# A decoder layer in three overlapped stages: second expert product two blocks behind the first, masks first, third norm applied by ScalarE

## The edit

The second product of a block is issued two blocks behind the first product instead of one, with three `hidden` buffers instead of two, and the last two second products of a tile close together. The blocks are dealt out anew over the steps of a turn, and block 0's first product stands before the weighted sums of the first half instead of after them. VectorE does the four masks of a half before the first row maximum, and its gatings in that step stand between the second and third maximum and after the fourth. The third norm is applied by ScalarE as an activation with scale and bias, the bias `-mean * rstd` being made by VectorE; VectorE did all four parts of it before.

```diff
-        hidden = [sb(f"hidden{n}", [P, TOK]) for n in range(2)]
+        hidden = [sb(f"hidden{n}", [P, TOK]) for n in range(3)]
...
-        FILL = [("half0", "ret", 2),
-                ("half1", "scores", 2), ("half1", "sims", 2), ("half1", "probs", 1), ("half1", "ret", 1),
+        FILL = [("half0", "probs", 2), ("half0", "ret", 2),
+                ("half1", "scores", 2), ("half1", "sims", 1), ("half1", "probs", 1),
                 ("joint", "begin", 1), ("joint", "inverse", 1), ("joint", "project", 1),
                 ("joint", "variance", 1), ("joint", "late", 1), ("joint", "after", 1),
-                ("half0", "scores", 1), ("half0", "sims", 1)]
+                ("half0", "scores", 2)]
...
                 if k >= 1:
                     hidden_of(f, k)
-                    from_experts(f, k - 1)
+                if k >= 2:
+                    from_experts(f, k - 2)
...
-                mm(Y[:, :], vals_sb[:, k, :], hidden[k % 2][:, :],
+                mm(Y[:, :], vals_sb[:, k, :], hidden[k % 3][:, :],
...
                     if g is not None and h == 0:
+                        from_experts(g, BLOCKS - 2)
                         from_experts(g, BLOCKS - 1)
...
+                    if f is not None and h == 0:
+                        hidden_of(f, 0)
                     fill(part_, "probs")
...
-                    if f is not None and h == 0:
-                        hidden_of(f, 0)
                     fill(part_, "ret")
...
                     if g is not None and h == 0:
                         root(2, g)
+                        act.wait_ge(shift_set, g + 1)
+                        act.wait_ge(stored, 16 * g + 16)
+                        for c in range(PAIRS):
+                            run(out_tok[:, c, :], h_tok[2][:, c, :], ACT.Identity, scale=rstd[2][:, c:c + 1],
+                                bias=shift_out[:, c:c + 1]).then_inc(out_set, 1)
...
-                if k >= 2:
-                    dve.wait_ge(pe_y, 16 * f + k - 1)
-                v.scalar_tensor_tensor(out=hidden[k % 2][:, :], in0=HB[k % 2][:, :], scalar=0.0,
+                if k >= 3:
+                    dve.wait_ge(pe_y, 16 * f + k - 2)
+                v.scalar_tensor_tensor(out=hidden[k % 3][:, :], in0=HB[k % 2][:, :], scalar=0.0,
...
                     if a is not None:
-                        mask(h, 0)
-                        mask(h, 1)
+                        for r in range(QUADS):
+                            mask(h, r)
                         largest(h, 0)
-                        mask(h, 2)
                         largest(h, 1)
-                        mask(h, 3)
+                    mine = tile_at(part_, "scores", f, g)
+                    blocks = list(blocks_at(part_, "scores"))
+                    if mine is not None:
+                        gate_block(mine, blocks[0])
+                    if a is not None:
                         largest(h, 2)
-                    fill(part_, "scores")
-                    if a is not None:
                         largest(h, 3)
+                    if mine is not None:
+                        gate_block(mine, blocks[1])
...
                     if g is not None and h == 0:
-                        dve.wait_ge(stored, 16 * g + 16)
-                        norm_apply(2, g, out_tok, out_set)
+                        dve.wait_ge(mo_set[2], 4 * g + 4)
+                        dve.wait_ge(rs_set[2], g + 1)
+                        v.scalar_tensor_tensor(out=shift_out[:, :], in0=moments[2][:, :, 0:1].rearrange("p c o -> p (c o)"),
+                                               scalar=-1.0, in1=rstd[2][:, :], op0=ALU.mult,
+                                               op1=ALU.mult).then_inc(shift_set, 1)
```

More of the change, by code:

```diff
@@ L148, in decoder_layer @@
         spare = sb("spare", [P, 1])
+        shift_out = sb("shift_out", [P, PAIRS])
         A = [ps("attn0"), ps("attn1")]
@@ L198, in decoder_layer @@
         stored = sem("stored")
+        shift_set = sem("shift_set")
         block = stack.enter_context(nc.Block())
@@ L246, in tile_at @@
         def tile_at(part_, step, f, g):
-            return g if part_ == "joint" or (part_, step) in (("half0", "scores"), ("half0", "sims")) else f
+            return g if part_ == "joint" or (part_, step) == ("half0", "scores") else f
         @block.sync
@@ L838, in turn @@
                         dve.wait_ge(x2c_set, g + 1)
+                        after(dve, out_set, 4 * g)
                         v.tensor_tensor(h_tok[2][:, :, :], toks(HB[0]), x2c_tok[:, :, :], ALU.add).then_inc(h_set[2], 1)
```

## What the kernel has to compute

```python
# x, ctx: (128, 64, 128)
x = layernorm(x + attn(x))                 # 16 heads of 8, causal softmax
x = layernorm(x + retention(x, ctx))       # 16 heads, xpos turns, decay mask, head norm, silu gate
x = layernorm(x + experts(x))

def experts(x):                            # 32 experts of 64 hidden units
    gates = sigmoid(x @ expert_sel.T)
    gate_full = gates kept at their 4 largest, 0 elsewhere
    scores = relu(einsum('nd,edf->nef', xt, keys)) * gate_full[:, :, None]
    return einsum('nef,efv->nv', scores, values)
```

## Where the time went without the edit

| | |
|---|---|
| time, median of 3 runs | 1102.32 us (1095.64 to 1103.77) |
| time of the profiled execution | 1105.83 us |
| its span | 1104.0 us |
| TensorE matmuls busy | 902.0 us (82%) |
| VectorE busy | 759.0 us (69%) |
| ScalarE busy | 371.1 us (34%) |
| GpSimd busy | 347.4 us (31%) |
| mean granted TensorE clock | 0.933 |
| chain that ended last | PE 53%, DVE 26%, issue 11%, ACT 5% |

### One profiled run, no edit

How to read it: one execution, slowest core, us unless ns; L and a number is a source line. 1 busy time by engine, 2 the same in 40 slices (tenths; PEclk the granted TensorE clock), 3 DMA queues, 4 the chain that set the end, 5 groups by cost and what they waited for, 6 DMA issues and landing times.

```text
span 1104.0 us, 26075 instructions
## 1 busy us (share of the span) xinstructions
PE 902.0 (82%) x10128; PEld 571.1 (52%) x10128; DVE 759.0 (69%) x1846; ACT 371.1 (34%) x787; POOL 347.4 (31%) x278
## 2 busy tenths in 40 slices
PE   3667698797979889797888879798888979887886
PEld 2445455454655555465555546465555546554543
DVE  2567677667686867767776786768687686776543
ACT  2334324234342333434242343334233343322110
POOL 4252415224141522414152432415152241413000
PEclk8677899898999999899999999899999999899988
DMA  4010614417062351707144170705325070713452
GB/s 163 1 30 11 150 26 104 91 29 164 4 140 49 87 106 29 163 10 152 31 110 82 42 150 27 165 0 131 62 76 117 29 164 0 157 26 85 81 124 50
DMA packets 59469, 88.81 MB, mean 80 GB/s; under 512 B 3376, under 2 KB 21936, under 8 KB 59184
## 3 DMA queue, kind: packets, MB, share of 16 engines
q1 hardware_dynamic: 59440, 88.41, 36.3%
HBM read 83.15 MB, written 5.24 MB: 80 GB/s over the span
## 4 chain that ended last, share of the span: by engine, by line
PE 53%; DVE 26%; issue 11%; ACT 5%; DMA 3%; DVEq 1%; SPq 1%; POOL 1%; ACTq 0%
PE expert_sum L387 15%; DVE probs L800 5%; DVE hidden L699 5%; DVE simT L824 4%; PE ret L329 3%; PE attn L329 3%; PE hid L373 2%; ACT probsT L628 2%; PE attn L357 2%; PE hid L375 2%; PE hid L374 2%; PE attn L344 2%; DMA gate_bc<-gate_rows 2%; DVE row_max L805 2%; PE attn L519 2%
## 5 line engine op out<-in xcount | busy, mean ns | idle before, releaser
L387 PE MATMUL expert_sum<-hidden,vals_sb 128*128 128x512 f32 x512 | 284.3, 638 | 89.3 <-DVE hidden L699 85.3
L699 DVE SCALAR_TENSOR_TENSOR hidden<-hid,gate_bc 128x512 f32<-128x512 f32 x256 | 171.2, 683 | 103.3 <-PE hid L375 97.4
L898 POOL TENSOR_TENSOR probs<-probs,row_max 128x512 f32<-128x512 f32 x128 | 133.2, 1043 | 187.2 <-DVE row_max L805 175.8
L387 PEld LDWEIGHTS expert_sum<-hidden,vals_sb 128*128 128x128 f32 x512 | 95.3, 198 | 150.4 <-DVE hidden L699 123.1
L878 POOL TENSOR_TENSOR k_exp<-kT,const 128x1024 f32<-128x1024 f32 x32 | 60.0, 1896 | 344.2 <-ACT kT L585 344.2
L373 PE MATMUL hid<-x2T_hi,keys_hi 128*128 128x512 f32 x256 | 162.4, 634 | 0.8 <-DVE h_tok L839 0.8
L612 ACT ACTIVATE probs<-probs 128x512 f32<-128x512 f32 x128 | 80.7, 630 | 227.3 <-POOL probs L898 227.3
L374 PE MATMUL hid<-x2T_lo,keys_hi 128*128 128x512 f32 x256 | 104.5, 408 | 0.0
L375 PE MATMUL hid<-x2T_hi,keys_lo 128*128 128x512 f32 x256 | 104.1, 407 | 0.0
L805 DVE TENSOR_REDUCE row_max<-probs 128x8 f32<-128x512 f32 x128 | 86.0, 675 | 0.0
L833 DVE TENSOR_REDUCE row_sum<-probs 128x8 f32<-128x512 f32 x128 | 78.9, 675 | 0.7 <-ACT probs L612 0.6
(11 more groups left out here) (114 smaller groups left out, 1581.0 us busy)
## 6 DMA issues: line engine op xcount, KB each, us to landing
gate_bc<-gate_rows SPq DMA_DIRECT2D x32, 1024.0 KB, 13.7
gate_bc<-gate_rows SPq DMA_DIRECT2D x64, 256.0 KB, 4.6
gate_bc<-gate_rows SPq DMA_DIRECT2D x32, 512.0 KB, 8.6
xT<-in_x_turned SPq DMA_DIRECT2D x16, 256.0 KB, 2.6
x_tok<-in_x SPq DMA_DIRECT2D x16, 256.0 KB, 3.1
cT<-in_ctx_turned SPq DMA_DIRECT2D x16, 256.0 KB, 2.7
out<-out_tok SPq DMA_DIRECT2D x16, 256.0 KB, 8.7
gate_bc<-in_keys SPq DMA_DIRECT2D x1, 1024.0 KB, 9.4
```

The source lines that it names most:

```text
L387: mm(Y[:, :], vals_sb[:, k, :], hidden[k % 2][:, :], start=(k == 0), stop=(k == BLOCKS - 1)).then_inc(pe_y, 1)
L699: v.scalar_tensor_tensor(out=hidden[k % 2][:, :], in0=HB[k % 2][:, :], scalar=0.0, in1=gate_bc[:, k, :], op0=ALU.max, op1=ALU.mult).then_i ...
L898: gp.tensor_tensor(s, s, top, ALU.subtract).then_inc(shifted, 1)
```

## Timing with the edit

Faster: a run takes 8.6% less time than it did.

The kernel after takes 1005.05 us (median; 1002.17 to 1009.68) against 1100.49 us for the kernel before with the runs made beside it: ratio 0.914, 95% interval 0.9088 to 0.9192.

What follows compares the result with a forecast made beforehand. TensorE, busy in 902 of 1104 us, was taken as the bound. Some 8 us per turn at best, cut to 3.3 us, gave 48 us over about 14.5 turns' worth: 1054 us, range 1020 to 1092.

Steps and rivals of the forecast that it cites:

- 5.4 us of waits ahead of the second product: TensorE's waits per turn before the second expert product, released by VectorE's gating; most of the 5.4 us was to go.
- 2 us ahead of the similarities: TensorE's wait before the similarities, released by the masks; about 2 of 2.3 us per turn was to go.
- 3.4 us of low clock: Lower granted TensorE clock behind the two long gaps, up to 3.4 us per turn; part was to go.
- the discount: Cut from some 8 us per turn at best to 3.3 us kept, for three things standing against the gain.
- a new gap of about 1.3 us ahead of block 0's first product: Block 0's first product, now ahead of the weighted sums, waits for the third residual sum on VectorE: about 1.3 us.
- a softmax about 1.3 us later: Maxima start about 1.3 us later, so GpSimd's subtractions, the exponentials and the row sums do too.
- VectorE's stop for the root: VectorE still stops for the root, though the third norm's four applications (1.11 us) go to ScalarE.
- The fear behind the discount: Waits only move to block 0's new place and the later softmax; in-order VectorE passes both to the gatings; 1120 us.

## Review

### Why the direction was right and the size was wrong

**The main cause.** The gain comes from issuing the second expert product two blocks behind the first. With that alone, and everything else as before, the kernel took 1020 us instead of 1102 us: 82 us of the 95 us that the whole change gave. With the whole change but the second product one block behind, it took 1071 us. Before, TensorE reached a block's second product before VectorE had gated that block, and stood 89.3 us in all ahead of those products, 85.3 us of it released by the gating; with the distance alone 4.3 us were left. Two blocks behind, the product needs a gating that the first product ahead of it already waits for.

**Right: where the time would come from.** The prediction counted, per turn, most of 5.4 us of waits ahead of the second product, 2 us ahead of the similarities, and part of 3.4 us of low clock: some 8 us, which leaves about 0.6 us for the clock. Over the 16 tiles the first fell by 78.5 us (4.9 per tile), the second by 33.2 us (2.1 per tile), and TensorE's busy time, at an unchanged number of matmuls, by 30.2 us (1.9 per tile). That is 8.9 us per tile; the part put down to the clock was three times what the sum had left for it.

**Wrong: the discount.** From some 8 us per turn the prediction kept 3.3 us, and so 48 us. It took off 4.7 us for three things: a new gap of about 1.3 us ahead of block 0's first product, a softmax about 1.3 us later, and VectorE's stop for the root. The gates of a tile are transposed once per turn; in the traces the first and the last of the 16 such matmuls start at 116.8 and 1056.4 us before, and at 113.0 and 951.2 us after. A turn thus went from 62.6 us (939.6 / 15) to 55.9 us (838.2 / 15), a gain of 6.8 us, twice what was kept. No row stood behind the size of the discount beyond the new gap and the later softmax, and what these cost was smaller:

- The new gap was sized well: block 0's first product waits 1.38 us for the third residual sum, 19.5 us over the run. With smaller waits, 27.0 us more stand ahead of the first products, 1.7 us per tile.
- The softmax was not 1.3 us later. GpSimd's four subtractions take one stretch in each half; in the first half it is this, before and then after:

```profile
567.76 4.61 POOL L898 TENSOR_TENSOR probs<-probs,row_max 128x512 f32<-128x512 f32 x4 [3.58 <-DVE row_max L805]
```

```profile
574.77 4.04 POOL L914 TENSOR_TENSOR probs<-probs,row_max 128x512 f32<-128x512 f32 x4 [4.78 <-DVE row_max L814]
```

VectorE's first mask starts at 565.81 us before and at 571.63 us after, so the last subtraction ends 6.56 us behind it before and 7.18 us after: 0.6 us later, and in the second half of the same turn not later at all (7.17 and 7.20 us). The maxima and the first subtraction do start 1.2 us later, but the others no longer wait for their maxima. In all, the transposes that end this chain wait 10.8 us more, 0.7 us per tile: 2.3 us for the exponentials and 8.5 us for the retention's similarities, which VectorE multiplies by the decay behind the maxima.
- VectorE's stop for the root grew from 0.4 to 1.5 us per turn, but it cost nothing that shows: with the norm back on VectorE the kernel took 1002 us, against 1005 us with the whole change, which the intervals do not tell apart.

So the costs come to 2.4 us per tile (1.7 and 0.7) where the prediction took off 4.7 us per turn. The gains of 8.9 us less 2.4 us are 6.5 us per tile, which is the 103.6 us between the two profiled executions. The fear behind the discount, that an in-order VectorE hands a closed wait on to the next thing it releases, can be measured: with the distance alone, 15.6 us (9.3 ahead of the similarities, 6.3 ahead of the first product) came back of 85 us, and 7.2 us more ahead of the scores of self attention, where no releaser is named.

**The clock.** The prediction read its 3.4 us per turn from one turn, in which the granted clock fell behind both long gaps, 2.3 us and 2.5 us. The stretches with the falls had a mean granted clock of 0.76 and 0.72; the same matmul took this at the lower and at the higher level:

```profile
571.55 0.63 PE L375 MATMUL hid<-x2T_hi,keys_lo 128*128 128x512 f32 x1
```

```profile
581.10 0.39 PE L375 MATMUL hid<-x2T_hi,keys_lo 128*128 128x512 f32 x1
```

Cut into stretches of 1 us, the granted clock is 0.50 from 571 to 574 us and 1.00 from 575 us on, so 0.76 is a mean of the two. The Trainium skill, on the page "TensorE: Matmul & The Clock Gate", section "Part 1: The HAM clock gate", says that the gate has just two states, 1.2 and 2.4 GHz; the trace agrees, with 0.50 and 1.00. The two durations above stand at 1.6 to each other and not at 2; the ends of matmuls are modelled in the trace.

That turn was not typical. From 300 to 900 us of the kernel before, TensorE stood 19 times for 2.3 to 2.5 us. Behind ten of these gaps the clock fell to 0.50, and behind nine it did not. The mean clock there is 0.97, by estimate 18 us lost (0.03 of 600 us), or 1.9 us per turn instead of 3.4. After, with no gap above 1.4 us between 300 and 900 us, the clock did not fall there. With the distance alone, the first half kept a gap of 2.27 us and the clock fell behind seven of eleven of them; with one more block put ahead of the similarities it stayed at 1.00. Why one such gap is followed by a fall and the next is not stays open.

**What the rest was worth.** The order of the masks and the move of the third norm gave nothing: with the masks between the maxima again the kernel took 1002.5 us, with the norm on VectorE again 1002.1 us, with both 997.9 us, against 1005 us. Masks first close 18.1 us of waits ahead of the similarities and open 18.8 us ahead of the transposes and the second product. What helped beside the distance was one block more ahead of the first half's similarities: distance and that block alone, on the kernel before, took 992.8 us. Why this is faster than the whole change is open. The 19.5 us that block 0's new place costs do not show in the sum: TensorE is idle for 129.6 us there and for 128.6 us with the whole change, and what differs is its busy time, 862.1 and 871.8 us. That place was not undone by itself, and the other blocks were dealt out differently too.

### What to carry to other kernels

Where an in-order engine waits for a result that another engine makes from its own last product, read the idle time ahead of that consumer and put the consumer one step further behind; a third buffer is all it costs, and here nearly three quarters of the closed wait went for good (62 of 85 us). Don't discount such a gain for waits that may move on unless rows show what would take them over: name the taker and size it. Read the clock over many turns, since one turn may show its worst. Put back each smaller part of a change by itself, since some of them trade one wait for another of the same size.

### What the runs showed of the hardware

In the kernel before, TensorE stood 19 times for 2.3 to 2.5 us between 300 and 900 us. Ten of these gaps were followed by a fall of the granted clock from 1.00 to 0.50, which began between 0.2 us before and 1.7 us after the end of the gap, and nine were not. With the distance alone it was seven of eleven gaps of 2.27 us; with the whole change but the second product one block behind, seven of twenty gaps of 1.9 and 2.2 us. Gaps of 1.2 and 1.8 us (before) and of 1.4 us (after) were followed by no fall in that stretch. So the length of a gap alone does not decide it, and what else does is open. In the kernel after, TensorE's busy time is 30.2 us less beside the 73.4 us of idle time; an estimated 18 us of it is the clock's between 300 and 900 us, and the rest is not shown.
